# Wide attention: the order of TensorE's work for two cycles of four key tiles at a time

**Profile.** How to read it: one execution, slowest core, us unless ns; L and a number is a source line. 1 busy time by engine, 2 the same in 40 slices (tenths; PEclk the granted TensorE clock), 3 DMA queues, 4 the chain that set the end, 5 groups by cost and what they waited for, 6 DMA issues and landing times. The chain is left out here.

```text
span 2881.6 us, 44441 instructions
## 1 busy us (share of the span) xinstructions
PE 2458.9 (85%) x16536; PEld 1418.8 (49%) x16536; DVE 1805.3 (63%) x3657; ACT 1304.9 (45%) x2521; POOL 462.0 (16%) x1186
## 2 busy tenths in 40 slices
PE   4478888888885888866866999999999999999767
PEld 4356666666663444434434455555545555455343
DVE  5555555555553688866775666666666666666444
ACT  2224444444443156652332555555555555555434
POOL 2523333333333122220000000000000000000000
PEclk9679999999997599987986999999999999999879
DMA  3633023311301313100000000000000000000000
GB/s 109 168 52 52 5 49 53 53 23 30 53 1 29 55 21 46 15 1 27 1 1 9 2 2 2 2 2 2 2 2 2 2 2 2 2 2 2 2 19 14
DMA packets 38036, 66.23 MB, mean 23 GB/s; under 512 B 24769, under 2 KB 26081, under 8 KB 32801
## 3 DMA queue, kind: packets, MB, share of 16 engines
q1 hardware_dynamic: 37826, 63.39, 11.3%
HBM read 30.68 MB, written 10.49 MB: 14 GB/s over the span
## 5 line engine op out<-in xcount | busy, mean ns | idle before, releaser
L1318 DVE TENSOR_REDUCE wide_part<-psum 128x1 f32<-128x512 f32 x1024 | 655.8, 682 | 154.7 <-PE psum L1301 149.0
L554 ACT ACTIVATE wide_probs<-psum 128x512 f32<-128x512 f32 x1024 | 528.6, 603 | 373.5 <-PE psum L1313 372.4
L521 PE MATMUL psum<-wide_probs,X 128*64 128x512 f32 x2048 | 495.7, 605 | 0.0
L1145 DVE TENSOR_REDUCE relative_part<-psum 128x1 f32<-128x512 f32 x360 | 233.1, 687 | 119.0 <-PE psum L1117 61.1
L1301 PE MATMUL psum<-XH,wide_QH 64*128 64x512 f32 x1024 | 240.7, 463 | 29.5 <-DVE wide_part L1318 28.8
L521 PEld LDWEIGHTS psum<-wide_probs,X 128*64 128x64 f32 x2048 | 124.2, 136 | 231.7 <-issue 148.7
L661 POOL TENSOR_TENSOR H<-H,wide_scaled 128x256 f32<-128x256 f32 x64 | 47.4, 741 | 1155.0 <-DVE wide_scaled L602 1155.0
L1308 PE MATMUL psum<-wide_QH,XH 64*128 64x512 f32 x512 | 201.1, 393 | 0.0
L1309 PE MATMUL psum<-wide_QH,XH 64*128 64x512 f32 x512 | 200.7, 392 | 0.0
L1312 PE MATMUL psum<-wide_QH,XL 64*128 64x512 f32 x512 | 200.6, 392 | 0.0
L1313 PE MATMUL psum<-wide_QH,XL 64*128 64x512 f32 x512 | 200.3, 391 | 0.0
(11 more groups left out here) (349 smaller groups left out, 4985.0 us busy)
## 6 DMA issues: line engine op xcount, KB each, us to landing
rel_L<-turned SPq DMA_DIRECT2D x32, 512.0 KB, 11.8
turned<-rconst_staged SPq DMA_DIRECT2D x32, 256.0 KB, 2.5
rel_Q<-rel_R SPq DMA_DIRECT2D x48, 128.0 KB, 5.5
rel_K<-rel_R SPq DMA_DIRECT2D x48, 128.0 KB, 6.2
causal_Q<-turned SPq DMA_DIRECT2D x42, 128.0 KB, 5.2
causal_K<-turned SPq DMA_DIRECT2D x18, 128.0 KB, 5.7
embed_ids<-tokens_dram SPq DMA_DIRECT2D x4, 512.0 KB, 6.0
rconst_turn<-rel_turn_dram SPq DMA_DIRECT2D x1, 2048.0 KB
```

Of the source, the lines that this page charges most:

```text
L521: last = nc.tensor.matmul(m.bank(O_BANK)[g * W:(g + 1) * W, seen:], ops.values_of(i.g, i.y * GROUP + r), probs[(i.cycle * GROUP + r) % AHE ...
L554: nc.scalar.activation(probs[n % AHEAD][:, seen:], m.bank(S0 + n % SBANKS)[:, seen:], ACT.Exp).then_inc(exp_done, 1)
L1145: return nc.vector.tensor_reduce(out, bank, axis=AX.X, op=ALU.max)
L1318: ops.maximum = lambda i, r, bank, out: nc.vector.tensor_reduce(out, bank, axis=AX.X, op=ALU.max)
```

**Old kernel.**

| what | value |
|---|---|
| median of 3 runs | 2891.45 us (2883.18 to 2891.58) |
| the profiled execution, its own time | 2883.3 us |
| its span | 2881.6 us |
| mean granted clock of TensorE | 0.933 |
| PE busy, whole span | 2458.9 us (85%) |
| DVE busy, whole span | 1805.3 us (63%) |
| ACT busy, whole span | 1304.9 us (45%) |
| PE, DVE, ACT busy from 2000 to 2200 us, inside the wide attention | 196.68, 132.37, 105.86 us |
| granted clock from 2000 to 2200 us | 1.00 |
| values matmuls (L521), first and last start | 1575.9 and 2709.2 us |
| maxima of the pieces (L1318), DVE, 1024 of them | 655.8 us busy, 682 ns each |
| exponentials (L554) of the wide attention, ACT, 1024 of them | 528.6 us busy, 603 ns each |

**Reference program.**

```python
def _L1_attn_ref(v, WQ, WK, WV, Wout, bout):
    ...
    q = (v @ WQ).reshape(B, S, H, C)
    k = (v @ WK).reshape(B, S, H, C)
    val = (v @ WV).reshape(B, S, H, C)
    scores = jnp.einsum('bshc,bthc->bsth', q, k) * SCALE
    A = jax.nn.softmax(scores, axis=2)
    u = jnp.einsum('bsth,bthc->bshc', A, val).reshape(B, S, H * C)
    return u @ Wout + bout
```

**Modification.** The list of steps is made for two cycles together.

The steps of a cycle are the same as before, but where `bounced` is set, the steps of an even cycle and of the one behind it are put in one new order: first pieces of the first cycle, the values of both cycles (with prep or join beside them), second pieces, a scores step, then first pieces of the second cycle, two scores steps, second pieces, and a scores step. Before, each cycle had first pieces, values, second pieces and both scores steps. The numbers of banks and buffers and the distances in cycles stay. The other two attentions keep their order.

```diff
@@ -345,6 +345,7 @@
 
 
 
+
     LEAD, PREP, JOIN = 6, 2, 2
     LAG = 3 if relative else 2
     cycles = []
@@ -364,7 +365,9 @@
         return i
 
     items = []
-    for s in range(-LEAD - PREP, len(cycles) + LAG + JOIN):
+
+    def parts(s):
+
         of, pieces = at(cycles, s + LEAD), []
         for x in range(0, QT, 2) if of else ():
             pieces.append([step("pieces", of, x)])
@@ -372,31 +375,37 @@
                 pieces[-1].insert(0, step("aux_pieces", of, x))
             pieces[-1][0].first = of[2] and x == 0
             pieces[-1][-1].corner = relative and x == QT - 2 and of[1] == of[0] % CHUNKS + 1
-        items += pieces[0] if of else []
+        if of and of[3]:
+            pieces[1].append(step("rows", of))
+        values, beside, behind, scores = [], [], [], []
         done = at(cycles, s - LAG)
         if done:
-            items.append(step("values", done))
-            items[-1].first, items[-1].last = done[2], done[3]
+            values.append(step("values", done))
+            values[-1].first, values[-1].last = done[2], done[3]
             if done[3]:
-                items.append(step("out", done))
-        behind = []
+                values.append(step("out", done))
         for kind, follow, due, now in (("prep", "low", at(cycles, s + LEAD + PREP), 2), ("turn", "place", at(cycles, s + LEAD - 1), 3),
                                        ("join", "joined", at(cycles, s - LAG - JOIN), 3)):
             if due and due[now] and (projected or kind != "prep") and not (bounced and kind == "turn"):
-                (behind if kind == "join" and (causal or relative) else items).extend([step(kind, due), step(follow, due)])
-        items += pieces[1] if of else []
-        if of and of[3]:
-            items.append(step("rows", of))
+                (behind if kind == "join" and (causal or relative) else beside).extend([step(kind, due), step(follow, due)])
         of = at(cycles, s)
         for r in range(0, GROUP, 2) if of else ():
-            scores = [step("scores", of, GROUP * of[1] + r)]
-            scores[0].corner = relative and r == 0 and of[1] == of[0] % CHUNKS + 1
-            if scores[0].corner or relative and scores[0].diagonal:
-                scores.insert(0, step("aux_scores", of, scores[0].x))
-                scores[0].corner = scores[1].corner
-            scores[0].first = of[2] and r == 0
-            items += scores
-        items += behind
+            pair = [step("scores", of, GROUP * of[1] + r)]
+            pair[0].corner = relative and r == 0 and of[1] == of[0] % CHUNKS + 1
+            if pair[0].corner or relative and pair[0].diagonal:
+                pair.insert(0, step("aux_scores", of, pair[0].x))
+                pair[0].corner = pair[1].corner
+            pair[0].first = of[2] and r == 0
+            scores.append(pair)
+        return pieces or [[], []], values, beside, scores or [[], []], behind
+
+    each = range(-LEAD - PREP, len(cycles) + LAG + JOIN)
+    for s in each if not bounced else ():
+        pieces, values, beside, scores, behind = parts(s)
+        items += pieces[0] + values + beside + pieces[1] + scores[0] + scores[1] + behind
+    for s in each[::2] if bounced else ():
+        (p0, v0, beside0, s0, _), (p1, v1, beside1, s1, _) = parts(s), parts(s + 1)
+        items += p0[0] + v0 + beside0 + v1 + beside1 + p0[1] + s0[0] + p1[0] + s0[1] + s1[0] + p1[1] + s1[1]
 
     slots = scores = masked = 0
     of = {}
```

**After the run.** Change in run time: +2.3%.

| kernel | median us | runs | ratio to the kernel before, 95% interval |
|---|---|---|---|
| before | 2891.51 (2883.18 to 2893.02) | 4 | |
| changed | 2956.59 (2956.11 to 2961.99) | 4 | 1.0231 (1.0217 to 1.0245) |

What follows compares the result with a forecast made beforehand. TensorE was taken to set the pace: pieces 0.33, values 3.68 and a 4.25 us stretch make 8.26 us per two cycles, 0.32 us more than before, 41 us over 128 pairs, giving 2932 us, range 2892 to 2968 us.

Steps and rivals of the forecast that it cites:

- The old order: Wide attention before the change: a cycle takes 3.90 us, two about 7.94 us with a 0.28 us VectorE wait once a chunk.
- TensorE sets the pace, and no work is removed: Wide attention: TensorE sets the pace at 3.90 us a cycle, and the change removes no work.
- The pieces behind the first scores step wait for VectorE: Stretch behind the values: the next pieces, due at 1.03 us, start at about 1.29 us, when VectorE frees the first bank.
- The fourth scores step waits for ScalarE: Same stretch: the fourth scores step starts at about 3.56 us and ends at 4.25, where work alone ends by 3.3.
- the stretch from the pieces behind the values: From the second pieces behind the values to the fourth scores step's end: 4.25 us, where work alone ends by 3.3.
- One entry to the values and one exit saved: Per two cycles: saves 0.06 us for the second values block and about 0.1 us for pieces now between scores.
- The way to the other side: Waits prove short, values' entry and exit cost over 0.1 us a side: pair 7.75 us, kernel 2867 us; chance of faster 0.16.

**Why the prediction was right in its direction and in its mechanism, and short on the size.**

The change made the kernel slower by 65 us (2891.5 to 2956.6 us, 2.3%). The prediction was 41 us, 2932 us with a range to 2968.

The main cause: with the values of two cycles put together, four scores steps (six matmuls each into two banks, which ScalarE reads for its exponentials) and four pieces steps (two matmuls each, of which VectorE takes the maxima) come in one stretch, from the pieces behind the values to the pieces ahead of the next ones, and TensorE asks for PSUM banks sooner than their readers give them back. A chunk, four cycles, has two such stretches: one behind the values with the projection called prep, one behind that called join. Two return times set the stretch. A scores step gets the two banks of the step two before it 2.07 us after that step began (matmuls, then two exponentials of ScalarE), and only 1.6 us of work lie between. A pieces step gets its bank 1.26 to 1.40 us after the pieces before it began (matmuls, then VectorE's first maximum; 1.26 us is seen where the exponentials are cut to a half), and 0.9 to 1.0 us lie between. The stretch takes 1.40 us to the second pieces, 0.32 us to the second scores step, 2.07 us to the fourth and 0.80 us for it: 4.59 us. The old order took 17.90 us for four cycles against 18.93 now; it would be matched at 4.12 us a stretch (the two stretches of a chunk take 9.27 us together, less 1.03, halved). In the old order pieces were 1.7 us or more apart and a scores bank was asked for again 3.9 us later, so neither return time showed, save once a chunk, where VectorE has a subtraction of the prep ahead of the maxima and the pieces wait 0.45 us. With exponentials and maxima both cut to half of the columns the new order took 2874.1 us and the old one 2872.8 us: 82 and 19 us less, and the difference of 64 us (60 us by the ratios to the kernel before) is the loss.

Point by point:

- TensorE sets the pace, and no work is removed: right. The stage went from 1133.3 to 1199.5 us, and PE's busy time in 200 us of it fell from 196.7 to 190.0 us.
- The pieces behind the first scores step wait for VectorE: right, sized too small. I took 1.29 us from one pieces step to the next, it is 1.40, and 1.50 behind a join, since VectorE then has the join's work ahead of the maxima. I had taken half of the two maxima's 1.29 us for the first and 0.07 us for the way back; one maximum takes 0.68 us by itself, and the pieces start some 0.16 us behind its end.
- The fourth scores step waits for ScalarE: right, 2.07 us after the second against my 2.01. I had taken half of the 2.06 us of four exponentials in a row for the two that matter; a pair by itself takes 1.08 us, not 1.03 (ScalarE's row at 2007.30 us).
- What was missing from the sum: a step that waited starts slowly. The first two scores matmuls behind a wait take 0.33 us to the next instead of 0.23 (2009.82 to 2010.15), so the last step takes 0.80 us and not 0.69; pieces behind a wait take 0.32 us where I took 0.26. With the two points above that is 0.11 + 0.06 + 0.06 + 0.11 = 0.34 us, and 4.25 + 0.34 is the measured 4.59 us. This is the term that was mis-sized: the stretch from the pieces behind the values, forecast at 4.25 us and measured at 4.59 and 4.68 us. Over 64 stretches of each kind it is 49 us. The pieces ahead of the values and the values themselves give 3 us of that back: two blocks take 3.59 us ahead of the join (2010.93 to 2014.52) and 3.74 us around the prep, where my sum has 3.68. (Two times the 1.86 us of the row less the 0.06 us that I named would have been 3.66 us.)
- What offset part of that: I sized the old order too small as well, 17.57 us for four cycles (4 times 3.90, the 0.28 us of idle time that the row shows, join and prep) against 17.90. From start to start that wait is 0.45 us (a scores step due to end at 2017.67, pieces at 2018.12), a slower start follows it, and the cycles take up to 0.03 us more than the one I had read. That is 0.33 us a chunk, 21 us. So 41 us, plus 46 us for the new order (18.93 less my 18.21, 64 times), less 21 us, is the 66 us that the stage shows. That the forecast was as near as 41 us is in part luck: with the old order sized right and the new one as I had it, the sum gives 20 us.
- One entry to the values and one exit saved, about 0.16 us a pair: right, a little less. With the readers' work cut to a quarter, so that no wait is left, a chunk takes some 0.25 us less than the old one without its wait (17.1 against 17.37 us), 0.12 us a pair, 16 us in all. A pieces step of two 64-row matmuls takes 0.23 us to the next start between scores steps (2006.90 to 2007.13 in the run with cuts to a quarter), and 0.31 to 0.34 us beside the values, which use all 128 rows (2010.62 to 2010.93 and 2006.03 to 2006.36 in the changed kernel). Of the tiling of the array, the Trainium skill says in its page "TensorEngine Tiling (Array Packing)", Key Properties: "Changing tiling mode (not just tile) drains the TensorE". The 0.1 us beside the values is in line with it, though the rows show no drain as such.
- The way to the other side (short waits, 2867 us) did not come about: even with exponentials and maxima of half the columns the new order takes 2874 us, and the entry and the exit saved are worth 0.12 us together, where that way has more than 0.1 us for each.

What I believed after the trace and the experiments corrected: that the stretch is one chain with nothing else behind it, VectorE's wait ahead of the second scores step and ScalarE's ahead of the fourth, so that taking away either wait gives about 60 us. The chain is there. With the maxima halved the second and the fourth scores step both came 0.27 to 0.29 us earlier, 2.07 us apart as before, and the kernel took 2921.1 us, 35 us less. But it is not alone. With the exponentials halved the kernel took 2940.6 us, only 16 us less: the pieces ahead of the next values then wait for VectorE, 1.26 us behind the ones before, a wait that had lain under ScalarE's, and the stretch is 4.36 us instead of 4.59. With both halved it took 2874.1 us, 82 us less, 31 us more than the two together, since the hidden wait went too. Moving the second cycle's first pieces behind the second scores step moved the waits as well: 4.45 us, and 2949.5 us.

**What to carry to other kernels.**

For each buffer that an engine shares with a slower reader, note the time from the start of the writing step to the return of the buffer, and the work that the order puts between that step and the next to take it. An even order hides return times of 2.07 and 1.26 us; bunching the same steps shows both, even where VectorE and ScalarE are busy only two thirds and half of the time. And an experiment that takes away one of two limits of like size can show only the distance to the other, as the halved exponentials did: take both away, and do the same to the old order as a control.

**What the runs showed of the hardware.**

- The first matmuls behind a wait on TensorE cost about 0.1 us beside the wait: 0.33 us to the next pair of matmuls (2009.82 to 2010.15) instead of 0.23 (2010.15 to 2010.38), at a granted clock of 1.00. A step whose banks came back just in time, with no wait recorded, was as slow (2008.43 to 2008.78, 0.35 us). So the same idle time costs more in many short waits.
- The idle time that a row shows for a matmul behind a wait is short of the cost from start to start: 0.28 against 0.45 us before, 0.20 against 0.38 us after.
- Cutting ScalarE's exponential from 512 to 256 and 128 columns took it from 599 to 381 and 275 ns, and VectorE's maximum from 683 to 417 and 283 ns: a good part of each does not shrink with the columns. So the return times stay long for cuts to a half: 1.64 us for the scores banks instead of 2.07, and 1.13 us for the pieces' bank instead of 1.40. The Trainium skill, "ScalarE: Activation LUTs", the section "What ACT_TABLE_LOAD costs", gives 186 ns and 0.833 ns a column for an activation with immediate scale and bias, an estimate of 612, 399 and 293 ns; the traces are 13 to 18 ns below it, and agree with its slope within 3% (218 ns from 512 to 256 columns, 106 ns from 256 to 128). The measured times are the ones used here.
